# Adjacency product with gate and layer norm: five woven blocks instead of three, six y banks, a halved start, low parts last, matmuls on ones first

**Trace summary.** The page is one execution under the profiler, slowest core; times in us unless marked ns, Lnnn a source line. Parts: engine busy times, 40 slices in busy tenths (PEclk is TensorE's granted clock), DMA queues, the critical chain, the costliest instruction groups (busy, mean ns, idle before and its releaser), DMA issues.

```text
span 733.6 us, 9503 instructions
## 1 busy us (share of the span) xinstructions
PE 715.4 (98%) x3200; PEld 591.9 (81%) x3200; DVE 645.7 (88%) x601; ACT 551.6 (75%) x440; POOL 50.6 (7%) x20
## 2 busy tenths in 40 slices
PE   5999999999999999999999999999999999999995
PEld 3778888788888888888888888888888888888884
DVE  4989999999999899999999989899898999889894
ACT  5877777878786877778777777777777776877772
POOL 0000000010101010110101010010101001010010
PEclk9999999999999999999999999999999999999999
DMA  8999999999999999999999999999999999999920
GB/s 356 417 419 418 419 417 420 422 420 421 420 422 406 396 365 402 367 411 362 404 359 396 377 399 372 421 350 401 377 374 419 347 407 373 382 402 358 414 98 15
DMA packets 42081, 277.37 MB, mean 378 GB/s; under 512 B 4800, under 2 KB 4928, under 8 KB 9536
## 3 DMA queue, kind: packets, MB, share of 16 engines
q1 hardware_dynamic: 39600, 272.91, 93.1%
q10 hardware_dynamic: 2448, 4.03, 1.5%
HBM read 272.73 MB, written 4.19 MB: 377 GB/s over the span
## 4 chain that ended last, share of the span: by engine, by line
PE 80%; DMA 14%; DVE 3%; ACT 2%; SPq 1%; issue 0%; ACTq 0%; DVEq 0%
PE y_acc L493 78%; DMA adj_raw<-adj_groups 14%; DVE adj_low L349 2%; PE agg L472 2%; ACT adj_high L235 2%; SPq L185 0%; SPq L200 0%; DVE x_stage L374 0%; DVE stats L383 0%; ACT x_stage L289 0%; SPq L191 0%; SPq L193 0%; ACT y_t L264 0%; ACTq L91 0%; ACT x_stage L277 0%
## 5 line engine op out<-in xcount | busy, mean ns | idle before, releaser
L349 DVE TENSOR_TENSOR adj_low<-adj_raw,adj_high 128x2048 fp32r<-128x2048 f32 (+1 forms) x261 | 579.9, 2252 | 67.7 <-ACT adj_high L235 66.8
L235 ACT ACTIVATE adj_high<-adj_raw 128x2048 fp32r<-128x2048 f32 (+1 forms) x261 | 488.3, 1883 | 140.8 <-PE y_acc L493 108.8
L493 PE MATMUL y_acc<-adj_high,x_high 128*128 128x512 f32 x1024 | 401.5, 392 | 9.8 <-DVE adj_low L349 9.8
L493 PE MATMUL y_acc<-adj_low,x_high 128*128 128x512 f32 x1024 | 399.4, 390 | 0.0
L493 PE MATMUL y_acc<-adj_high,x_low 128*128 128x512 f32 x1024 | 399.2, 390 | 0.0
L493 PEld LDWEIGHTS y_acc<-adj_high,x_high 128*128 128x128 f32 x1024 | 192.8, 188 | 52.2 <-issue 10.9
L493 PEld LDWEIGHTS y_acc<-adj_high,x_low 128*128 128x128 f32 x1024 | 192.8, 188 | 40.3
L493 PEld LDWEIGHTS y_acc<-adj_low,x_high 128*128 128x128 f32 x1024 | 192.8, 188 | 39.2
L541 POOL TENSOR_TENSOR residual<-x_high,x_low 128x512 f32<-128x512 f32 x16 | 50.4, 3152 | 652.2 <-DVE rows L374 275.3
L289 ACT ACTIVATE rows<-rows,shift,rstd 128x128 f32<-128x128 f32 x32 | 13.2, 484 | 12.7 <-DVE shift L424 12.7
L289 ACT ACTIVATE x_stage<-x_stage,shift,rstd 128x128 f32<-128x128 f32 x30 | 12.4, 484 | 12.5 <-DVE shift L424 12.5
(11 more groups left out here) (24 smaller groups left out, 43.9 us busy)
## 6 DMA issues: line engine op xcount, KB each, us to landing
adj_raw<-adj_groups SPq DMA_DIRECT2D x254, 1024.0 KB, 7.8
x_stage<-x_rows SPq DMA_DIRECT2D x16, 256.0 KB, 17.1
adj_raw<-adj_groups SPq DMA_DIRECT2D x4, 512.0 KB, 5.7
out_rows<-rows ACTq DMA_DIRECT2D x8, 256.0 KB, 6.7
out_rows<-x_stage ACTq DMA_DIRECT2D x7, 256.0 KB, 7.0
out_rows<-x_stage SPq DMA_DIRECT2D x1, 256.0 KB, 2.0
weights<-w_agg ACTq DMA_DIRECT2D x1, 64.0 KB, 5.0
gate_logits<-gate_w ACTq DMA_DIRECT2D x1, 32.0 KB, 3.0
```

The source lines that it names most:

```text
L235: nc.scalar.activation(adj_high[:, ring_slot, part], adj_raw[:, slot, part], ACT.Copy).then_inc(high_ready, end - first)
L349: nc.vector.tensor_tensor(adj_low[:, g % RING, part], adj_raw[:, g % SLOTS, part], adj_high[:, g % RING, part].bitcast(F32), ALU.subtract)\
L493: last = nc.tensor.matmul(y_acc[:, bank, :], x_part[:, chunk, :], adj_part[:, g % RING, part], start=(chunk == 0 and n == 0), stop=(chunk ...
```

**Starting point.**

| what | value |
|---|---|
| median of 3 runs | 735.33 us (735.31 to 735.83) |
| the profiled execution's own time | 735.47 us |
| its span | 733.6 us |
| busy: TensorE, VectorE, ScalarE | 715.4, 645.7, 551.6 us |
| first product of y starts | 8.68 us |
| last product of y done, by the chain of waits | 724.20 us |
| DMA, 20 to 40 us and 400 to 440 us | 420 and 382 GB/s |

**Computes.**

```python
# x: 8192 x 128 f32, adj: 8192 x 8192 f32, w: 8192, W_agg: 128 x 128
def reference(x, adj, w, W_agg):
    agg = relu((adj @ x) @ W_agg)
    s = sigmoid(w)[:, None]
    x = x + s * agg + (1.0 - s) * x
    m = mean(x, axis=-1); v = var(x, axis=-1)
    return (x - m) / sqrt(v + 1e-5)
```

**Patch.** The first five blocks are woven instead of three. y gets six PSUM banks in turn, and the second product's result shrinks from four banks to two, with two tiles in one bank, so that at the end ScalarE waits for pairs of tiles. The ends of the first blocks are set 11 groups apart instead of 12. The first 16 groups, and the first x transfer, are loaded and split in halves; the two small loads move from ScalarE's queue to SyncE's, behind the first 8 groups. TensorE multiplies, for a group or half a group, all high by high chunks, then those with low x, and those with low adjacency last, and it waits for the high parts and the low parts separately. Before the first product it does 12 matmuls on a tile of ones, whose results are not used; ScalarE does a first one-element copy ahead of its first wait for data. The loops over the later blocks are written out.

```diff
-WOVEN = 3
+WOVEN = 5
 WOVEN_GROUPS = WOVEN * GROUPS
 ORDER = [(n % WOVEN, n // WOVEN) for n in range(WOVEN_GROUPS)] + \
         [(b, g) for b in range(WOVEN, BLOCKS) for g in range(GROUPS)]
-BANKS = 4
+BANKS = 6
+HALVED = 2 * SLOTS
+WARM_UPS = 12
 X_SLOTS = 4
...
-SPACING = 12
+SPACING = 11
...
-    return b % BANKS if b < STEADY - 1 else 2 + b % 2
+    return b % BANKS
...
-        agg = psum("agg", [P, TILES, BLOCK])
+        agg = psum("agg", [P, TILES, BLOCK // 2])
...
                 sp.wait_ge(low_ready, GROUP_CHUNKS * (SLOTS * (round_ - 1) + slot + 1))
             def load(round_, slot):
-                sp.dma_start(adj_raw[:, slot, :], adj_groups[round_ * SLOTS + slot])\
+                sp.dma_start(adj_raw[:, slot, :], adj_groups[round_ * SLOTS + slot - HALVED])\
                   .then_inc(adj_landed[slot], 16)
+            def load_half(n, half, landed):
+                part = slice(half * EDGE * BLOCK, (half + 1) * EDGE * BLOCK)
+                sp.dma_start(adj_raw[:, n % SLOTS, part], adj_halves[n, half]).then_inc(landed, 16)
...
+            def load_first():
+                for half, (landed, x_half_landed) in enumerate(((half_landed[0], half_x_landed),
+                                                                (adj_landed[0], x_landed[0]))):
+                    part = slice(half * EDGE, (half + 1) * EDGE)
+                    sp.dma_start(x_stage[:, 0, part, :].rearrange("p t d -> p (t d)"),
+                                 x_halves[half]).then_inc(x_half_landed, 16)
+                    load_half(0, half, landed)
             def load_x(n):
                 if n >= X_SLOTS:
                     sp.wait_ge(x_low_ready, GROUP_CHUNKS * (n - X_SLOTS + 1))
-                sp.dma_start(x_stage[:, n % X_SLOTS, :, :].rearrange("p t d -> p (t d)"), x_rows[n])\
+                sp.dma_start(x_stage[:, n % X_SLOTS, :, :].rearrange("p t d -> p (t d)"), x_rows[n - 1])\
                   .then_inc(x_landed[n % X_SLOTS], 16)
             for n, (b, g) in enumerate(ORDER[:WOVEN_GROUPS]):
+                if n == 0:
+                    load_first()
+                    continue
                 if b == 0:
                     load_x(g)
-                if n == 0:
-                    load_pieces(0, 0, first_piece_landed)
-                    continue
+                if n == SLOTS:
+                    sp.dma_start(gate_logits[:, :, :], gate_w).then_inc(logits_landed, 16)
+                    sp.dma_start(weights[:, :], w_agg).then_inc(weights_landed, 16)
                 if n >= SLOTS:
                     free_slot(n // SLOTS, n % SLOTS)
-                load(n // SLOTS, n % SLOTS)
+                if n < HALVED:
+                    load_half(n, 0, half_landed[n % SLOTS])
+                    load_half(n, 1, adj_landed[n % SLOTS])
+                else:
+                    load(n // SLOTS, n % SLOTS)
...
                 nc.scalar.activation(adj_high[:, ring_slot, part], adj_raw[:, slot, part],
                                      ACT.Copy).then_inc(high_ready, end - first)
-            def split_group(s, g, has_before, in_pieces=False, early=None):
+            def split_group(s, g, has_before, in_pieces=False, early=None, times=1):
...
                 nc.scalar.activation(x_high[:, part, :], x_stage[:, n % X_SLOTS, :, :], ACT.Copy)\
                   .then_inc(x_high_ready, GROUP_CHUNKS)
+            def split_first():
+                for half, (landed, x_half_landed) in enumerate(((half_landed[0], half_x_landed),
+                                                                (adj_landed[0], x_landed[0]))):
+                    part = slice(half * EDGE, (half + 1) * EDGE)
+                    act.wait_ge(x_half_landed, 16)
+                    nc.scalar.activation(x_high[:, part, :], x_stage[:, 0, part, :], ACT.Copy)\
+                      .then_inc(x_high_ready, EDGE)
+                    act.wait_ge(landed, 16)
+                    split_high(0, 0, half * EDGE, (half + 1) * EDGE)
...
                     act.wait_ge(agg_ready, TILES * (b + 1))
                 for t in range(TILES):
                     if tile_by_tile:
-                        act.wait_ge(agg_ready, TILES * b + t + 1)
+                        act.wait_ge(agg_ready, TILES * b + t // 2 * 2 + 2)
                     nc.scalar.activation(rows[parity][:, t, :], agg[:, t, 0:D], ACT.Relu,
                                          scale=gate[:, b, t:t + 1]).then_inc(gated_ready, 1)
...
-            act.dma_start(gate_logits[:, :, :], gate_w).then_inc(logits_landed, 16)
-            act.dma_start(weights[:, :], w_agg).then_inc(weights_landed, 16)
+            act.wait_ge(eps_ready, 1)
+            nc.scalar.activation(std[:, 0:1], eps[:, 0:1], ACT.Copy)
+            split_first()
             for n, (b, g) in enumerate(ORDER[:WOVEN_GROUPS]):
+                if n == 0:
+                    continue
                 if b == 0:
                     split_x_high(g)
-                split_group(n // GROUPS, n % GROUPS, n >= RING, in_pieces=n == 0,
-                            early=first_piece_landed if n == 0 else None)
-                if n == RING:
+                split_group(n // GROUPS, n % GROUPS, n >= RING, in_pieces=n < HALVED,
+                            early=half_landed[n % SLOTS] if n < HALVED else None,
+                            times=n // SLOTS + 1)
+                if n == HALVED:
                     act.wait_ge(logits_landed, 16)
                     nc.scalar.activation(gate[:, :, :], gate_logits[:, :, :], ACT.Sigmoid)\
                       .then_inc(gate_ready, 1)
...
                 nc.vector.tensor_tensor(x_low[:, part, :], x_stage[:, n % X_SLOTS, :, :],
                                         x_high[:, part, :].bitcast(F32), ALU.subtract)\
                   .then_inc(x_low_ready, GROUP_CHUNKS)
+            def split_first():
+                for first in (0, EDGE):
+                    end = first + EDGE
+                    dve.wait_ge(x_high_ready, end)
+                    nc.vector.tensor_tensor(x_low[:, first:end, :], x_stage[:, 0, first:end, :],
+                                            x_high[:, first:end, :].bitcast(F32), ALU.subtract)\
+                      .then_inc(x_low_ready, EDGE)
+                    split_low(0, 0, first, end)
...
             nc.vector.memset(eps[:, :], EPS).then_inc(eps_ready, 1)
+            nc.vector.memset(adj_low[:, RING - 1, 0:BLOCK].bitcast(F32), 1.0).then_inc(ones_ready, 1)
+            split_first()
             for n, (b, g) in enumerate(ORDER[:WOVEN_GROUPS]):
+                if n == 0:
+                    continue
                 if b == 0:
                     split_x_low(g)
-                split_group(n // GROUPS, n % GROUPS, in_pieces=n == 0)
+                if n == RING - 1:
+                    dve.wait_ge(warmed_up, 1)
+                split_group(n // GROUPS, n % GROUPS, in_pieces=n < HALVED)
...
                     pe.wait_ge(gated_ready, TILES * b)
                 second_product(0, TILES)
-            def multiply(s, g, chunk_group, bank):
-                for c in range(GROUP_CHUNKS):
-                    chunk = chunk_group * GROUP_CHUNKS + c
-                    if c % EDGE == 0:
-                        pe.wait_ge(low_ready, CHUNKS * s + GROUP_CHUNKS * g + c + EDGE)
-                    part = slice(c * BLOCK, (c + 1) * BLOCK)
-                    for n, (x_part, adj_part) in enumerate(
-                            ((x_high, adj_high), (x_high, adj_low), (x_low, adj_high))):
-                        last = nc.tensor.matmul(y_acc[:, bank, :], x_part[:, chunk, :],
-                                                adj_part[:, g % RING, part],
-                                                start=(chunk == 0 and n == 0),
-                                                stop=(chunk == CHUNKS - 1 and n == 2))
+            def one_product(chunk_group, c, bank, g, x_part, adj_part, start=False, stop=False):
+                return nc.tensor.matmul(y_acc[:, bank, :],
+                                        x_part[:, chunk_group * GROUP_CHUNKS + c, :],
+                                        adj_part[:, g % RING, c * BLOCK:(c + 1) * BLOCK],
+                                        start=start, stop=stop)
+            def multiply(s, g, chunk_group, bank, in_halves=False, with_x=False):
+                before = CHUNKS * s + GROUP_CHUNKS * g
+                x_before = GROUP_CHUNKS * chunk_group
+                size = EDGE if in_halves else GROUP_CHUNKS
+                for first in range(0, GROUP_CHUNKS, size):
+                    end = first + size
+                    if with_x:
+                        pe.wait_ge(x_high_ready, x_before + end)
+                    pe.wait_ge(high_ready, before + end)
+                    for c in range(first, end):
+                        one_product(chunk_group, c, bank, g, x_high, adj_high,
+                                    start=chunk_group == 0 and c == 0)
+                    if with_x:
```

(81 more changed lines are left out.)

**Effect.** New time over old: 0.9975, so close to no change.

The changed kernel takes 733.53 us (median of 9 runs, 732.76 to 734.35) against 735.31 us (735.04 to 735.83) for the kernel before; the ratio is 0.9975, 95% interval 0.9966 to 0.9985. It is 1.8 us faster, where 5.5 us were forecast. The profiled execution after has its own time of 734.03 us and a span of 732.2 us; it is 0.5 us slower than the median, so its trace shows somewhat more waiting than most executions have.

The account below looks back on a forecast made before the run. TensorE was taken to bound the kernel from about 136 us, with 710.9 us of work. An earlier start (1.7 us) and less lost time (3.8 us) sum to 5.5 us, giving 729.8 us, between 728.2 and 732.2 us.

Parts of the forecast that it names:

- 5.5 us were forecast: Whole kernel: 1.7 us from the earlier start and 3.8 us from TensorE's lost time; faster given 0.91.
- The pace of TensorE does not change: TensorE's products: 0.2268 us each, 43.54 us for a block's 192, which the change cannot shorten.
- the forecast's 710.9 us of work: TensorE's total work: 3072 products at 0.2268 us plus 16 blocks' small second products at 0.89 us.
- The first product starts near 6.9 us: Kernel start: high parts first need only ScalarE's end, so TensorE starts near 6.9 us instead of 8.68 us.
- the 0.4 us assumed: Kernel start: smaller x transfer and moving the two small loads bring the half group perhaps 0.4 us earlier.
- The tail stays, give or take 0.2 us: Kernel end, behind TensorE's work: the 9.4 us tail stays, give or take 0.2 us.
- Transfers run ahead of TensorE from group 2 on: Early groups: five woven blocks spread x over more groups; TensorE's loss after its start is 0.8 instead of 4.6 us.
- the forecast's count: TensorE's work counted with the second products of all 16 blocks, 710.9 us, putting the loss before at 4.6 us.
- The forecast's own way to the other side: First 16 groups: less efficient half transfers take 3.3 us each, losing 9 us, giving 739 us; slower given 0.03.
- A share of the gain, 1.7 us, comes from the earlier start: Kernel start: TensorE's first product moving from 8.68 to near 6.9 us shortens the kernel by 1.7 us.
- The matmuls on ones remove the slow first products: Before TensorE's first product: matmuls on ones fill the waiting time, so the slow first products should go.

**Why the forecast had the sign right and the size wrong.**

The main cause of the measured outcome: TensorE's end is set by the moment at which the supply of groups last lets it wait, and not by when it starts. In the changed kernel that moment is 60.41 us, because the halved groups came no faster than TensorE used them up: one in 2.69 us at best and in 2.83 us on the average, against 2.72 us. The first product came 1.9 us earlier (6.78 instead of 8.68 us), but 5.8 us were lost after it, as against 5.5 us before. With groups 1 to 15 loaded whole, and the sigmoid (and the two small loads) moved to where nothing waits for them, the kernel took 731.61 us: 1.9 of the 3.7 us that were missing came back. The sign was right because five blocks were woven, which puts off part of x: with three, and all else of the change, the gain was gone (735.23 us, against 735.43 us for the kernel before beside it).

- The pace of TensorE does not change: right. A product takes 0.227 us before and after. But the forecast's 710.9 us of work up to the end of y holds the second products of all 16 blocks, 0.89 us each, and those of the last block come behind y, in the tail. The work is 710.0 us, and before the change 5.5 us were lost, not 4.6 us.
- The first product starts near 6.9 us: 6.78 us, but by another way, so the number is luck in part. ScalarE had split the half group at 6.09 us, 1.1 us earlier than before and not the 0.4 us assumed; the 12 matmuls on ones held TensorE until 6.78 us. With one such matmul the first product came at 6.08 us.
- The tail stays, give or take 0.2 us: right, 9.6 us of the span behind y instead of 9.4 us; ScalarE now waits for pairs of second products, and the piece in that chain takes 0.70 instead of 0.47 us.
- Transfers run ahead of TensorE from group 2 on, so TensorE loses only 0.8 us after its start: this is the step that failed. It lost 5.8 us (4.9 us by the forecast's count). ScalarE began the second halves of groups 1 and 15 at 10.63 and 50.20 us, so a group took 39.57 / 14 = 2.83 us, and TensorE needs 12 x 0.2268 = 2.72 us. Even in the undisturbed stretch from group 10 to group 15 (36.77 to 50.20 us) it was 2.69 us, so TensorE could not build a store. It lost 1.6 us in group 0, where the forecast had allowed 0.8 us for everything, 1.1 us behind a late half of group 8, and 2.2 us at groups 16 and 17, where the groups became whole again.
- Why the supply was slow, first part: halves. From 15 to 45 us the DMA engines moved 406 GB/s in the changed kernel and 419 GB/s before, both fully busy. With groups 1 to 15 loaded whole, and still split and multiplied in halves, they moved 418 GB/s, a group took 2.62 us in the stretch from group 10 to group 15, group 16 was split 1.65 us earlier, and the kernel took 732.27 us instead of 733.53. About 1.0 us of the 1.65 us is this pace (an estimate, 14 groups at 0.07 us); the rest is a group 1 that was complete 0.23 us earlier and a shorter late spell at groups 8 and 9. The Trainium skill (DMA: Bandwidth & Descriptors, Rules for kernel authors) asks for 1 MiB or more in a DMA for the highest bandwidth; the runs here agree, with 3% between 512 KB and 1 MB. The halves also cut the piece of each partition from 8 to 4 KB, and no run separates the two.
- Second part: the sigmoid after group 16. Its table load and itself keep ScalarE for 1.54 us, just where the halves end and TensorE has nothing in store, so group 17 came late. With it moved 48 groups later and nothing else changed the kernel took 732.50 us, and TensorE's last wait, at 60.41 us, was gone, worth about 0.65 us. (Another 0.75 us of the gain in that trace is an earlier group 16, for which no reason was found: one half of group 8 was less late there.) The Trainium skill (ScalarE activation tables: per-element evaluation and per-set limits, What a function is on this engine) gives 1283 ns between two functions of different sets; the trace agrees, 1.28 us.
- Third part, of which the cause is open: the late half of group 8. Half of group 8 came 1.4 us late in the trace of the changed kernel, and TensorE lost 1.1 us behind it. The two small loads, which were put just ahead of group 8, are not shown to be the cause: with only the sigmoid moved, and the small loads still there, the time was that of the run with both moved (732.50 and 732.63 us), and with whole transfers and both late group 9 came 1.5 us late.
- With whole transfers, and the sigmoid and the small loads late, 731.61 us were measured, and 3.4 us lost after the start (2.5 us by the forecast's count, against its 0.8). The time is inside the range of the forecast; 2.3 us are lost in the first two groups, where the second half of group 0 and group 1 come later than assumed.
- The forecast's own way to the other side, half transfers that run less efficiently, was a mechanism that acted. It was priced as a run of 3.3 us a group and a loss of 9 us, and held unlikely; at 2.69 to 2.83 us a group it cost part of the gain, not all.
- A share of the gain, 1.7 us, comes from the earlier start: the start came, but its gain was lost again. With three woven blocks and all else of the change the kernel took 735.23 us against 735.43 us before (ratio 0.9997, 0.9988 to 1.0006), though TensorE started at 6.57 us: it lost 7.2 us after that. With the halves and the sigmoid as they were put, the early start became time only together with five woven blocks. What the earlier start brings without halves, and what five woven blocks bring with the old start, was not run.
- The matmuls on ones remove the slow first products: nearly, since two still took 0.43 us each (6.78 to 7.63 us), and it is worth nothing. With one such matmul instead of 12 the kernel took 733.32 us, and TensorE's last wait ended at 60.40 us, as with 12 (60.41 us).

**What to carry to other kernels.**

Where a stream of transfers nearly matches the engine that it feeds (here 2.62 to 2.83 us a group against 2.72 us), an earlier start or a quicker first stretch of the engine can turn into a longer wait later: find the last wait for data, and ask what moves that. Smaller pieces made the first one come earlier and the later ones later here (group 1 began to be split at 9.37 us in halves and at 10.40 us whole, group 16 at 52.68 and 51.03 us), so cut the first transfer alone, and let the splits of later ones be finer than the transfers. Put one-time work of a helper engine, such as a table load, where the fed engine has a store, not into the stretch that is short.

**What the runs showed of the hardware.**

- With 512 KB in a transfer the DMA engines moved 406 to 408 GB/s over 15 to 45 us, with 1 MB 418 to 419 GB/s, each time with a share of 1.01 to 1.03. That costs 0.04 us per half, or 0.07 us a group, most of the margin of 0.10 us that whole transfers leave (2.62 against 2.72 us). Whether the size of the transfer counts, or that of the piece for a partition (4 and 8 KB), was not tested.
- In the first microseconds the rate is lower and differs from kernel to kernel: from 4 to 8 us 377 GB/s before, 288 after, 331 with groups 1 to 15 whole. In the changed kernel it was 418 GB/s from 8 to 10 us. Why was not tested.
- In the changed kernel one half of group 8 came 1.4 us late (ScalarE idle 1.60 us before it, at 30.97 us). Between 26 and 28 us an instruction transfer of one packet took 3.5% of the 16 engines, so 1.1 us of one engine. The two lie near each other; that one causes the other was not tried. With the small loads and the sigmoid late a like packet lies between 26 and 28 us, and ScalarE was idle for only 0.47 us before the half at 30.80 us.
